# Fewer ring loads per tile, whole token loads and an earlier wo in an eight-core attention layer

## What was changed

A tile's tokens are loaded in one DMA in slot 1 instead of four in slots 0 to 2. On cores with 18 query tiles, `ring_loads` plans at most one ring tile for each query tile (two before), unless more is needed: 1 in each of query tiles 0 to 33, where it was 2 in tiles 0 to 6, none in 7 and 8, 1 in 9 to 17, 2 in 18 to 21, 1 in 22, 27 and 28. Tiles 18 and up are pass 2. For the other cores the plan stays. Of wo's pieces, 3, 6, 6 and 1 are issued in the last two tiles of pass 1 and the first two of pass 2, where it was 2, 4, 4, 5 and 1 in the last two tiles of pass 1 and the first three of pass 2.

```diff
@@ pe_q
-        e.wait_ge(K.ld_un[i % 2], 64 * (i // 2 + 1))
+        e.wait_ge(K.ld_un[i % 2], 16 * (i // 2 + 1))
@@ ring_loads
-    m, plan = R.OFF + 2, []
+    m, plan, most = R.OFF + 2, [], 2 if R.OFF else 1
...
-        while m < 2 * R.NT and release(R, m) < a and (len(now) < 2 or m <= need):
+        while m < 2 * R.NT and release(R, m) < a and (len(now) < most or m <= need):
@@ pool_phase_b1
-            if a == R.NQ - 2 and h in (4, 6):
-                load_wo(e, K, R, h // 2 - 2)
-            if a == R.NQ - 1 and h % 2 == 0:
-                load_wo(e, K, R, 2 + h // 2)
+            if a == R.NQ - 2 and h in (3, 5, 7):
+                load_wo(e, K, R, h // 2 - 1)
+            if a == R.NQ - 1 and h < 6:
+                load_wo(e, K, R, 3 + h)
@@ pool_phase_b2
-            if i == 0 and h % 2 == 0:
-                load_wo(e, K, R, 6 + h // 2)
-            if i == 1 and h in (0, 2, 4, 6, 7):
-                load_wo(e, K, R, 10 + (h + 1) // 2)
-            if i == 2 and h == 0:
+            if i == 0 and h < 6:
+                load_wo(e, K, R, 9 + h)
+            if i == 1 and h == 0:
                 load_wo(e, K, R, 15)
@@ sp_un_load
-def sp_un_load(e, K, R, i, qd):
+def sp_un_load(e, K, R, i):
...
-    e.dma_start(out=K.unTB[i % 2][:, qd * 512:(qd + 1) * 512],
-                in_=K.unTs[i][:, qd * 512:(qd + 1) * 512]).then_inc(K.ld_un[i % 2], 16)
+    e.dma_start(out=K.unTB[i % 2], in_=K.unTs[i]).then_inc(K.ld_un[i % 2], 16)
@@ sp_phase_b1
-    for qd in range(4):
-        sp_un_load(e, K, R, 0, qd)
+    sp_un_load(e, K, R, 0)
...
-    for qd in range(4):
-        sp_un_load(e, K, R, 1, qd)
+    sp_un_load(e, K, R, 1)
...
-            if h < 3 and a + 2 < R.NQ:
-                for qd in ((0,), (1, 2), (3,))[h]:
-                    sp_un_load(e, K, R, a + 2, qd)
+            if h == 1 and a + 2 < R.NQ:
+                sp_un_load(e, K, R, a + 2)
```

## What the kernel has to compute

```python
x = x + 0.5 * ffn(layernorm(x))      # ffn: softmax gate over 8 experts, best 2 of them, rank 16
x = x + attn(layernorm(x))           # below
x = x + 0.5 * ffn(layernorm(x))

# attn(h): 16 heads of 128, window of 1024
q, k, v = rope(h @ wq), rope(h @ wk), h @ wv
valid = (k_pos > q_pos - 1024) & (k_pos <= q_pos)
p = softmax(where(valid, q @ k.T * 128 ** -0.5, neg))
out = (p @ v) @ wo
```

## Where the time went without the edit

| what | us |
|---|---|
| median of 3 runs | 1641.81 |
| lowest and highest | 1639.36, 1646.37 |
| the profiled execution's own time | 1641.73 |
| its span, slowest core (core 2) | 1640.2 |
| spans of the even cores 0, 2, 4, 6 | 1630.6, 1640.2, 1621.0, 1623.8 |
| spans of the odd cores 1, 3, 5, 7 | 1600.3, 1592.6, 1613.8, 1612.4 |
| TensorE busy on core 2 | 1405.7 (86%) |
| VectorE, ScalarE, GpSimd busy on core 2 | 903.1, 699.1, 398.6 |

### Profiler output for the unedited kernel

How to read it: one execution, slowest core, us unless ns; L and a number is a source line. 1 busy time by engine, 2 the same in 40 slices (tenths; PEclk the granted TensorE clock), 3 DMA queues, 4 the chain that set the end, 5 groups by cost and what they waited for, 6 DMA issues and landing times.

```text
span 1640.2 us, 31005 instructions; the slowest of 8 cores (1592.6 to 1640.2 us)
## 1 busy us (share of the span) xinstructions
PE 1405.7 (86%) x8836; PEld 736.4 (45%) x8836; DVE 903.1 (55%) x1860; ACT 699.1 (43%) x1428; POOL 398.6 (24%) x797
## 2 busy tenths in 40 slices
PE   2479799999999999979898999845899999999992
PEld 2234344444444444434455555432455555555541
DVE  4473334456564631435466777722566777677752
ACT  2464312222212124335455555532556666656531
POOL 0001202212222112012114444442111233333311
PEclk9789899999999999999999999956999999999995
DMA  9779846999998569579999999999899989988951
GB/s 268 256 225 253 174 96 165 158 167 183 186 198 175 124 191 333 148 157 175 194 183 187 187 194 184 197 224 240 162 184 196 189 189 197 176 184 177 171 138 61
DMA packets 509789, 305.22 MB, mean 186 GB/s; under 512 B 432528, under 2 KB 451984, under 8 KB 507312
## 3 DMA queue, kind: packets, MB, share of 16 engines
q1 hardware_dynamic: 455568, 171.74, 56.1%
q0 software_dynamic: 41376, 106.23, 24.9%
q10 hardware_dynamic: 12672, 25.17, 5.2%
HBM read 155.34 MB, written 65.60 MB: 135 GB/s over the span
## 4 chain that ended last, share of the span: by engine, by line
PE 34%; DMA 22%; SPq 21%; issue 10%; DVE 7%; ACT 5%; POOL 1%; DVEq 0%; ACTq 0%; POOLq 0%
SPq L1750 18%; PE ps_all L488 13%; PE ps_all L726 8%; DMA work<-work 8%; PE ps_all L592 3%; DMA xu<-wq 3%; PE ps_all L681 2%; DMA xu<-x_ext 2%; PE ps_all L645 2%; DMA kT_s<-work 2%; DVE stat L820 2%; DMA v_s<-work 2%; DMA work<-xu 2%; DMA w<-x_ext 2%; SPq L1867 1%
## 5 line engine op out<-in xcount | busy, mean ns | idle before, releaser
L488 PE MATMUL ps_all<-w,work 128*128 128x512 bf16 x2304 | 522.1, 385 | 5.3 <-ACT work L1165 3.1
L1030 DVE TENSOR_REDUCE nm<-ps_all 128x1 f32<-128x1024 f32 (+7 forms) x288 | 292.6, 1017 | 174.7 <-PE ps_all L656 157.2
L488 PEld LDWEIGHTS ps_all<-w,work 128*128 128x128 bf16 x2304 | 226.9, 99 | 283.0 <-issue 25.4
L1325 ACT ACTIVATE work<-ps_all,nm 128x1024 bf16<-128x1024 f32 (+7 forms) x224 | 215.7, 963 | 220.9 <-DVE nm L1030 192.8
L726 PE MATMUL ps_all<-w,work 128*128 128x512 bf16 x1152 | 292.0, 386 | 14.7 <-DVE work L907 7.4
L592 PE MATMUL ps_all<-w,work 128*128 128x512 bf16 x1152 | 278.3, 387 | 5.4 <-ACT work L1165 2.9
L681 PE MATMUL ps_all<-w,work 128*128 128x128 bf16 x1856 | 141.5, 223 | 64.8 <-POOL work L1595 31.4
L681 PEld LDWEIGHTS ps_all<-w,work 128*128 128x128 bf16 x1856 | 121.7, 100 | 104.2 <-issue 73.3
L592 PEld LDWEIGHTS ps_all<-w,work 128*128 128x128 bf16 x1152 | 108.7, 100 | 122.4 <-issue 15.0
L726 PEld LDWEIGHTS ps_all<-w,work 128*128 128x128 bf16 x1152 | 105.9, 99 | 121.4 <-issue 27.7
L820 DVE BATCH_NORM_STATS2 stat<-xu 128x6 f32<-128x512 f32 x192 | 128.6, 690 | 35.8 <-DMA xu<-x_ext 22.2
(11 more groups left out here) (90 smaller groups left out, 1451.1 us busy)
## 6 DMA issues: line engine op xcount, KB each, us to landing
tab<-x_ext SPq DMA_DIRECT2D x72, 256.0 KB, 4.6
y<-work POOLq DMA_DIRECT2D x72, 256.0 KB, 3.4
xu<-x_ext SPq DMA_DIRECT2D x15, 1024.0 KB, 6.8
xu<-wq SPq DMA_DIRECT2D x13, 1024.0 KB, 8.6
w<-wk ACTq DMA_DIRECT2D x12, 1024.0 KB, 8.0
w<-wv ACTq DMA_DIRECT2D x12, 1024.0 KB, 8.3
unT_s<-work POOLq DMA_DIRECT2D x18, 512.0 KB, 5.3
kT_s<-work POOLq DMA_DIRECT2D x72, 128.0 KB, 2.7
```

What stands on the lines that cost most here:

```text
L488: i = e.matmul(K.bank(kv_bank(r)), K.unT[t % G][:, c * 128:(c + 1) * 128], K.w(w, qd, c), start=(c == 0), stop=(c == NCH - 1))
L1030: e.reduce_max(K.nm[:, n % 4:n % 4 + 1], reg[:, 0:128 * len(kv)], axis=AX, negate=True).then_inc(S.a_max, 1)
L1325: e.activation(p[:, 0:w], K.ps[:, (n % 2) * 1024:(n % 2) * 1024 + w], AF.Exp, bias=K.nm[:, n % 4:n % 4 + 1], accum_out=K.sums[:, n % 16:n ...
```

## A guess before measuring

The prediction took the even cores to bound the kernel, by SyncE's queue in the first tiles and transfers at the change of passes: 7 + 8 - 3 = 12 us gained, so about 1630 us, range 1607 to 1650.

## Timing with the edit

The edit saved 1.1% of the run time.

The changed kernel takes 1623.32 us (median of 4 runs, 1618.83 to 1629.56) against 1642.03 us before: the ratio is 0.9892, with a 95% interval of 0.9862 to 0.9922, so 1.1% faster. Executions in which a die ran at a lower granted clock, or that took over 1.5% more than the fastest of their kernel, count in no ratio and no mean here; with the ring loads alone the second rule leaves out two, of 1653.24 and 1654.02 us. In the profiled execution (1629.56 us, the longest of the four) the even cores took 1628.0, 1624.5, 1598.5 and 1620.5 us and the odd ones 1594.9 to 1603.9 us. TensorE is busy as long as before on the slowest core, 1402.6 us.

The account below looks back on a forecast made before the run.

Parts of the forecast that it names:

- 7 us for the first tiles: First query tiles, even cores: SyncE's queue limits; token loads give at most 11 us, taken as 7 as the limit shifts.
- 8 us for the change of passes: Change of passes: transfers are the limit; fewer ring loads and earlier wo pieces give a net gain of 8 us.
- 3 us paid later: Later tiles of pass 2: nine ring loads return, 2.7 us each; 3 us of these 24 are charged.
- the 11.62 us for wo in the chain of waits: Change of passes: the chain of waits holds 11.62 us for the last pieces of wo.
- 11 us of wo moving ahead of transposes: Change of passes: five wo pieces more by the end of pass 2's first tile, 11 us ahead of transposes.
- 9 us of ring loads: Change of passes: four ring loads fewer in four tiles, 2.2 us each, so 9 us of transfers leave.
- the rival, in which all 24 us are paid: Pass 2 limited by transfers, piled-up wo delays transposes as much as it saves: 1659 us; chance of slower 0.19.
- The even cores set the end: Whole kernel: even cores, 1621 to 1640 us against 1593 to 1614 us odd, set the time until odd end last.

## Review

### Why the prediction was right, and where its terms were wrong

The main cause: the gain comes from the first eight query tiles of pass 1 on the cores with 18 query tiles, 208.0 to 193.4 us in the mean of the four, and there from fewer issues on SyncE's queue together with fewer ring loads. The token load joined alone took off 7.2 us, one ring load for each tile alone 2.2 us, both without wo's part 13.4 us (to 194.6 us). The earlier issue of wo gave nothing: over the whole kernel, on one chip, the two other parts took 24.6 us off the even cores, and the whole change 15.8 us.

The forecast of 1630 us in a range of 1607 to 1650 us held (1623.32 us measured), in part by luck. Its sum was 7 us for the first tiles, 8 us for the change of passes and 3 us paid later; in the profiled stretches the first gave 14.6 us, the second cost 3.8 us and the third cost nothing. The first term was too small and the second had the wrong sign, and these errors made up for each other.

- *The issue time of SyncE's queue limits the first tiles; 7 us for joining the token loads and for five ring loads fewer.* Right in kind, too small. On core 2 a tile's four token loads took 471 ns each to issue and held 8.4% of the chain of waits; as one load 472 ns and 0.5%. That the issues count and not the length of the rows is shown by four loads of 4096-byte rows, in place of 1024-byte ones, with which the tiles stayed at 207.2 us; that it is also the one slot in which the joined load stands was not tried. The 7.2 us that the token load gave alone is what the whole term was set at. The mis-sized part is the ring loads, which the prediction passed over in one clause: 2.2 us alone and 6.2 us (200.8 to 194.6 us) once the token loads no longer stood in the queue. That the two give more here than their sum would fit two limits in the same tiles that cover each other, but the 4.0 us are little above the 2.5 us by which the same code differs between executions, and over the whole kernel the two parts add up (14.6 and 8.3 to 11.7 us alone, 24.6 us together). Which transfer delays which transpose was not tried.
- *Fewer transfers at the change of passes; a net gain of 8 us.* Wrong. The 96.1 us from the last product for q to the first transpose of the last mixture became 99.9 us, and 98.3 us in a second measurement. The prediction did not say how its 8 us come out of its numbers. It took the 11.62 us for wo in the chain of waits for time to be won; TensorE itself waited 3.8 us for wo there, and 0.7 to 5.5 us on the other even cores. Fewer ring loads ended that wait without help: with them alone, and wo in its old places, TensorE waited for wo on none of the four even cores, and the stretch fell to 89.2 us. The prediction did count 11 us of wo moving ahead of transposes, but set them against 9 us of ring loads as if only the sum of bytes mattered. With token and ring loads changed and wo left in its old places this stretch took 92.2 us, on the same chip as 98.3 us with wo early: the wait for wo turned into a longer wait for masks behind late transposes (on core 2, 16.7 us with wo in its old places and 24.0 us with wo early). So the early wo costs about 6 us of what the rest gains; the size is rough, since six of eight cores took 101.1 to 106.4 us and two 85.3 and 88.7 us.
- *The ring loads are paid for later in pass 2; 3 us.* No cost was seen: this stretch took 452.4 us before and 452.3 us after, with nine loads more, and 452.3 us in the mean of the four kernels with the old plan against 452.5 us in that of the four with the new one. Single entries scatter by 5.1 us, so 3 us is not far from what can be told; the rival, in which all 24 us are paid, is ruled out.
- *The even cores set the end.* Right, with little room left. On one chip the four even cores took 1630.2 us in the mean of nine runs before, 1614.4 us with the whole change (five runs) and 1605.6 us with wo put back (four runs). That is 8.8 us for wo's part, while the median of the slowest core differs by 6.1 us (1616.54 against 1622.59 us). In one run of each of the two an odd core ended last.

The Trainium skill ("DMA: Bandwidth & Descriptors", Rules for kernel authors) says that DMAs spread over SyncE, ScalarE and GpSimd run on the same 16 engines and interleave, so that spreading saves only the sequencer's issue time. No run here spreads loads over other queues. That they interleave agrees with the runs: five pieces of wo issued earlier on GpSimd's queue lengthened the change of passes by 6.1 us, with landings of transposes from SyncE's queue of up to 15.5 us on core 2 where they took up to 10.5 us with wo in its old places. The same section advises to join small transfers into a large one, since under 64 KB most of the time is overhead; here 128 KB loads were still worth joining, for a queue whose issue time was on the chain of waits, and the larger packets alone were worth nothing that could be told from scatter (207.2 against 208.0 us).

### What to carry to other kernels

Where a queue's issuing holds most of the chain of waits, count its issues: here joining four loads gained 7.2 us in 208 us, and longer rows in as many loads gained nothing that could be told. Try the parts of a change apart as well as together: one of these three cost 8.8 us of what the other two gained, and the whole was still faster than before. A wait for a bulk load in the chain need not be time to be won by issuing it earlier: ask which latency-critical transfers it will then stand in front of, read what the engine itself waits for, and see whether another part of the change ends the wait already.

### What was not expected of the hardware

A load's issue time on SyncE's queue hardly differs between the three shapes tried: 468 ns for 32 partitions of 4096 bytes, 471 ns for 128 of 1024 bytes, and 472 ns for 128 of 4096 bytes, in the median. And from 1060 to 1100 us of the changed kernel, at the change of passes, core 2's TensorE had a granted clock of 0.50, the lower of its two levels (1.2 GHz); it was busy for 13.32 of these 40 us and waited 20.6 us for masks, which waited for transposes.
